# A graph layer's ramp: sums cleared at once, seven edge groups gathered from x, 49 neighbouring nodes per partition

## The diff under test

- `agg` is cleared in three pieces with no wait before them: blocks 0 to 7 on GpSimd, 8 to 29 on ScalarE (a broadcast copy of a zero row), 30 to 49 on VectorE. `agg_zero` counts three.
- RAW becomes 7, so seven groups are gathered from x, one behind the other.
- In the table stage, a partition holds 49 neighbouring nodes instead of every 128th, both in the loads from x and in the stores to the table.
- VectorE works out `inside` and `target` ahead of the moments instead of behind the last chunk.
- `dst` is loaded on ScalarE's queue; SyncE issues the store of the spare rows right behind the table's stores, and the loads of the small weights only after the table has landed.

```diff
--- before.py
+++ after.py
@@ -27,7 +27,8 @@
 CONSTS = 16
 EMPTY = 18
 SHARE = 17 * P
-RAW = 6
+RAW = 7
+CLEARED = (8, 30)
 DENSE_BLOCKS = (0, 3, 6, 9, 18, 47)
 DENSE_GAP = (1.25, 2.3)
 MERGE_CLAIMS = ((28, 12), (32, 16), (36, 20), (40, 24), (44, 28))
@@ -475,8 +476,7 @@
                 if not isinstance(v, int):
                     sp.sem_inc(gate_sp, 1)
 
-            sp.dma_start(dst_i[:, :], dst).then_inc(dst_in, 16)
-            x_v, table_v = (t.rearrange("(b p) d -> p b d", p=P) for t in (x, table))
+            x_v, table_v = (t.rearrange("(p b) d -> p b d", p=P) for t in (x, table))
             sp.dma_start(src_sb[:, :], src).then_inc(src_in, 16)
             for c in range(0, LC_N, 2):
                 s = slice(first_of[c], first_of[c + 1])
@@ -485,6 +485,9 @@
                 s = slice(first_of[c], first_of[c + 1])
                 sp.wait_ge(feat_ready, first_of[c + 1])
                 sp.dma_start(table_v[:, s, :], xs[:, s, :]).then_inc(table_out, 16)
+            sp.wait_ge(consts, CONSTS)
+            sp.dma_start(out[NP:NP + P, :], empty_row[:, 0:D]).then_inc(trash_out, 16)
+            sp.wait_ge(table_out, 16 * LC_N)
             sp.dma_start(ws_sb[:, :, :], w_self.rearrange("(k p) n -> p k n", p=P)).then_inc(small_in, 16)
             sp.dma_start(wn_sb[:, :, :], w_neigh.rearrange("(k p) n -> p k n", p=P)).then_inc(small_in, 16)
             sp.dma_start(bg_sb[:, :], b_gnn.broadcast_to([P, D])).then_inc(small_in, 16)
@@ -492,9 +495,6 @@
             sp.dma_start(br_sb[:, :], b_r.broadcast_to([P, NE])).then_inc(small_in, 16)
             sp.dma_start(gb_sb[:, 0, :], gamma).then_inc(small_in, 16)
             sp.dma_start(gb_sb[:, 1, :], beta).then_inc(small_in, 16)
-            sp.wait_ge(consts, CONSTS)
-            sp.dma_start(out[NP:NP + P, :], empty_row[:, 0:D]).then_inc(trash_out, 16)
-            sp.wait_ge(table_out, 16 * LC_N)
 
             def load_nodes(S, n, b):
                 s = S.slot(n, XF)
@@ -675,9 +675,7 @@
             for s in range(2 * (RAW - GS)):
                 pool.memset(rows[s][:, :, D:D + 1], 1.0).then_inc(ring_ones, 1)
 
-            def clear(lo, hi):
-                for b in range(lo, hi):
-                    pool.memset(agg[:, b, :], 0.0).then_inc(agg_zero, 1)
+            pool.memset(agg[:, 0:CLEARED[0], :], 0.0).then_inc(agg_zero, 1)
 
             def gather(t):
                 g, q = NG - 1 - t, t % GS
@@ -713,15 +711,10 @@
                                             bass.IndirectOffsetOnAxis(slots_at(main, n)[:, c:c + 1], 0)).then_inc(taken[i % MERGE_SEMS], 16)
 
 
-            cleared = NB + 1 - (LC_N - 2) * LC
-            clear(0, cleared)
             pool.wait_ge(src_in, 16)
             pool.wait_ge(ring_ones, 1 + 2 * (RAW - GS))
-            for c in range(LC_N - 2):
-                if c < RAW:
-                    gather(c)
-                pool.wait_ge(stats_ready, c + 2)
-                clear(cleared + c * LC, cleared + (c + 1) * LC)
+            for t in range(RAW):
+                gather(t)
             pool.wait_ge(table_out, 16 * LC_N)
             for t in range(END):
                 if RAW <= t < NG:
@@ -771,11 +764,14 @@
                 if not isinstance(v, int):
                     act.sem_inc(gate_act, 1)
 
-            x_v = x.rearrange("(b p) d -> p b d", p=P)
+            act.dma_start(dst_i[:, :], dst).then_inc(dst_in, 16)
+            x_v = x.rearrange("(p b) d -> p b d", p=P)
             for c in range(1, LC_N, 2):
                 s = slice(first_of[c], first_of[c + 1])
                 act.dma_start(xs[:, s, :], x_v[:, s, :]).then_inc(x_in[c], 16)
             act.wait_ge(consts, CONSTS)
+            lo, hi = CLEARED
+            act.copy(agg[:, lo:hi, :], empty_row[:, :].unsqueeze(1).broadcast_to([P, hi - lo, R])).then_inc(agg_zero, 1)
 
             def root_of(c):
                 lo, hi = first_of[c], first_of[c + 1]
@@ -1207,8 +1203,25 @@
                 return after
 
             dve.sem_inc(m_add, 1)
+            dve.memset(agg[:, CLEARED[1]:NB + 1, :], 0.0).then_inc(agg_zero, 1)
             dve.wait_ge(dst_in, 16)
             dve.tensor_copy(base_f, dst_i[0:1, :].rearrange("p (g t) -> p g t", t=GT)[:, :, 0]).then_inc(base_ready, 1)
+            dve.wait_ge(base_bc, 1)
+            dve.wait_ge(consts, CONSTS)
+            link(dve.tensor_copy(base_i[:, :], product_b[:, 0:NG]))
+
+
+            by_group = inside[:, :].rearrange("p (g t) -> p g t", t=GT)
+            link(dve.tensor_tensor(by_group, dst_i[:, :].rearrange("p (g t) -> p g t", t=GT),
+                                   base_i[:, :].unsqueeze(2).broadcast_to([P, NG, GT]), ALU.subtract))
+            dve.tensor_scalar(dst_i[:, :], dst_i[:, :], P - 1, None, ALU.bitwise_and)
+            link(dve.tensor_scalar(target[:, :], inside[:, :], float(P), None, ALU.is_lt))
+            link(dve.scalar_tensor_tensor(out=inside[:, :], in0=inside[:, :], scalar=0.0, in1=target[:, :],
+                                          op0=ALU.is_ge, op1=ALU.mult))
+            link(dve.scalar_tensor_tensor(out=target[:, :], in0=dst_i[:, :], scalar=1.0, in1=inside[:, :],
+                                          op0=ALU.add, op1=ALU.mult))
+            link(dve.tensor_scalar(target[:, :], target[:, :], -1.0, None, ALU.add))
+
             def moments_of(c):
                 lo, hi = first_of[c], first_of[c + 1]
                 dve.wait_ge(x_in[c], 16)
@@ -1259,23 +1272,8 @@
                                   target[:, g * GT:(g + 1) * GT].unsqueeze(2).broadcast_to([P, GT, P]),
                                   ALU.is_equal).then_inc(hot_ready, 1)
 
-            dve.wait_ge(base_bc, 1)
-            dve.wait_ge(consts, CONSTS)
-            link(dve.tensor_copy(base_i[:, :], product_b[:, 0:NG]))
-
-
-            by_group = inside[:, :].rearrange("p (g t) -> p g t", t=GT)
-            link(dve.tensor_tensor(by_group, dst_i[:, :].rearrange("p (g t) -> p g t", t=GT),
-                                   base_i[:, :].unsqueeze(2).broadcast_to([P, NG, GT]), ALU.subtract))
-            dve.tensor_scalar(dst_i[:, :], dst_i[:, :], P - 1, None, ALU.bitwise_and)
-            link(dve.tensor_scalar(target[:, :], inside[:, :], float(P), None, ALU.is_lt))
-            link(dve.scalar_tensor_tensor(out=inside[:, :], in0=inside[:, :], scalar=0.0, in1=target[:, :],
-                                          op0=ALU.is_ge, op1=ALU.mult))
             raw_scales(0)
             raw_scales(1)
-            link(dve.scalar_tensor_tensor(out=target[:, :], in0=dst_i[:, :], scalar=1.0, in1=inside[:, :],
-                                          op0=ALU.add, op1=ALU.mult))
-            link(dve.tensor_scalar(target[:, :], target[:, :], -1.0, None, ALU.add))
             one_hots(0)
             one_hots(1)
             down = reach[:, :, :].rearrange("o j e -> o (j e)")[:, 0:NG]
@@ -1285,7 +1283,7 @@
             link(dve.tensor_scalar(base_i[:, :], base_i[:, :], P - 1, None, ALU.bitwise_and))
             link(dve.tensor_scalar(in_second[:, :], base_i[:, :], iota_p[:, 0:1], None, ALU.is_gt))
             link(dve.tensor_scalar(in_first[:, :], in_second[:, :], -1.0, 1.0, ALU.mult, ALU.add))
-            dve.wait_ge(agg_zero, NB + 1)
+            dve.wait_ge(agg_zero, 3)
 
             def claims():
```

## The computation

```python
# x [6250, 256], src, dst [100000] (dst ascending)
f = layernorm(x)
agg = segment_sum(f[src], dst); deg = segment_sum(1, dst)
x = x + f @ W_self + (agg / max(deg, 1)) @ W_neigh + b
xn = layernorm(layernorm(x)) * gamma + beta        # the second one inside the expert layer
top2 of xn @ Wr + br, w = softmax over the two
x = x + sum over the chosen e of w_e * (gelu(xn @ W1[e] + b1[e]) @ W2[e] + b2[e])
```

## Where the time went without the edit

| what | us |
|---|---|
| median of 3 runs (lowest, highest) | 1282.73 (1279.85, 1288.03) |
| the profiled execution: its time, its span | 1287.98, 1286.1 |
| busy in the span: PE, VectorE, GpSimd, ScalarE | 1098.7, 860.2, 951.6, 427.4 |
| granted TensorE clock, share of full | 0.96 |

### One profiled run, no edit

One profiled execution on the slowest core, in us unless ns is written; L12 is line 12 of the kernel. 1 busy time (PEld: TensorE's weight loads), 2 busy tenths in 40 slices (PEclk: granted clock), 3 DMA queues, 4 the chain that ended last, 5 costly groups with the idle time before them and its releaser, 6 DMA issues.

```text
span 1286.1 us, 22195 instructions
## 1 busy us (share of the span) xinstructions
PE 1098.7 (85%) x6356; PEld 973.6 (76%) x6357; DVE 860.2 (67%) x2801; ACT 427.4 (33%) x804; POOL 951.6 (74%) x1027
## 2 busy tenths in 40 slices
PE   0277999999989789999997888987899887998987
PEld 0166888888877779898986777876788776877876
DVE  6775665767777567767876676755577764655447
ACT  4622232332434233443443334433333321311131
POOL 5857777777776777777777777777777777777774
PEclk9878999999999899999999999988999999999989
DMA  9869998876646556676666656656587669676666
GB/s 331 282 211 363 317 313 265 267 253 193 205 136 203 168 188 220 196 228 187 216 194 192 211 170 191 196 163 209 180 264 232 211 206 269 220 235 219 216 196 227
DMA packets 174489, 287.57 MB, mean 224 GB/s; under 512 B 25632, under 2 KB 105888, under 8 KB 174240
## 3 DMA queue, kind: packets, MB, share of 16 engines
q1 hardware_dynamic: 123232, 153.76, 36.4%
q0 software_dynamic: 45696, 124.88, 32.2%
q10 hardware_dynamic: 5440, 7.47, 1.7%
HBM read 228.81 MB, written 57.20 MB: 222 GB/s over the span
## 4 chain that ended last, share of the span: by engine, by line
PE 64%; DVE 11%; POOL 10%; issue 9%; DMA 3%; ACT 1%; SPq 1%; DVEq 1%; POOLq 0%; ACTq 0%
PE bank L965 21%; PE bank L1041 16%; PE bank L1067 9%; POOL ring L690 8%; PE bank L1075 6%; PE bank L953 3%; PE bank L994 3%; PE bank L996 2%; DVE heap L1469 1%; PE bank L1091 1%; DVE agg L1312 1%; DMA heap<-in_x 1%; PE bank L1102 1%; PE bank L1011 1%; POOL expert_rows L698 1%
## 5 line engine op out<-in xcount | busy, mean ns | idle before, releaser
L690 POOL DMA_INDIRECT ring<-feature_table,src_sb x760 | 745.3, 981 | 252.8 <-issue 218.1
L965 PE MATMUL bank<-ring,onehot 128*128 128x257 f32 x1552 | 398.6, 402 | 124.5 <-issue 63.5
L965 PEld LDWEIGHTS bank<-ring,onehot 128*128 128x128 f32 x1552 | 305.7, 201 | 185.5 <-issue 131.8
L867 ACT ACTIVATE heap<-heap 128x512 f32<-128x512 f32 x139 | 87.6, 630 | 330.6 <-DVE heap L1469 330.5
L1469 DVE TENSOR_TENSOR heap<-bank,b_sb 128x512 f32<-128x512 f32 x139 | 95.8, 689 | 145.3 <-PE bank L1041 77.3
L1067 PE MATMUL bank<-heap 128*128 x728 | 179.1, 390 | 11.8 <-DVE y_out L1478 6.1
L1041 PE MATMUL bank<-row_t,heap 128*128 128x128 f32 x1456 | 178.4, 276 | 0.6 <-DVE heap L1469 0.6
L1041 PEld LDWEIGHTS bank<-row_t,heap 128*128 128x128 f32 x1456 | 172.8, 193 | 2.1 <-issue 0.8
L1312 DVE SCALAR_TENSOR_TENSOR agg<-bank,in_first,agg 128x257 f32 x196 | 94.3, 481 | 118.3 <-PE bank L965 68.6
L1067 PEld LDWEIGHTS bank<-heap 128*128 128x128 f32 x728 | 135.2, 193 | 29.1 <-issue 12.8
L1258 DVE TENSOR_TENSOR onehot<-iota,target 128x512 f32<-128x512 f32 x196 | 134.1, 685 | 8.4 <-DVE xf L1329 5.5
(11 more groups left out here) (190 smaller groups left out, 1265.5 us busy)
## 6 DMA issues: line engine op xcount, KB each, us to landing
heap<-in_w SPq DMA_DIRECT2D x139, 512.0 KB, 5.1
expert_out<-empty_row SPq DMA_DIRECT2D x68, 256.0 KB
ring<-feature_table,src_sb POOLq DMA_INDIRECT x760
row<-expert_rows SPq DMA_DIRECT2D x91, 128.5 KB, 4.4
xf<-in_x SPq DMA_DIRECT2D x49, 128.0 KB
ff<-feature_table SPq DMA_DIRECT2D x49, 128.0 KB
expert_out<-inside SPq DMA_DIRECT2D x46, 128.0 KB
expert_out<-y_out SPq DMA_DIRECT2D x45, 128.0 KB
```

The lines of the kernel that those rows point to most:

```text
L690: pool.indirect_dma_start(group_row(t, i)[:, 0:D], None, x if t < RAW else table, bass.IndirectOffsetOnAxis(src_sb[:, k:k + 1], 0)).then_i ...
L867: act.activation(hid[s], hid[s], ACT.Gelu).then_inc(S.gelu, 1)
L965: last = pe.matmul(bank[t % 2][:, 0:D + 1], onehot[:, q, i, :], group_row(t, i), start=(i == 0), stop=(i == GT - 1))
```

## On the chip

New time over old: 0.988, so faster.

| | before | changed |
|---|---|---|
| median (lowest to highest), us | 1282.74 (1279.85 to 1288.03) | 1269.52 (1264.79 to 1274.06) |
| ratio, 95% interval | | 0.988, 0.9847 to 0.9913 |
| span of the profiled execution, us | 1286.1 | 1263.9 |
| VectorE busy in the first 76 us | 54.7 | 65.7 |
| PE busy in the first 76 us | 13.6 | 21.1 |

The gain is 13.2 us, 1.0%. The two profiled spans differ by 22.2 us, more than the medians do: the changed kernel's four times fall into 1264.8, 1265.9 and 1273.1, 1274.1, and the profile is one of the short ones. Measured once more beside other variants it had a ratio of 0.9903 (0.9872 to 0.9933) and a span of 1273.0 us. The first interval stands for a gain of 11 to 20 us, the second for 9 to 16; both allow 11 to 16.

A forecast was written before the change was run, and what follows sets the result against it. The ramp sets the pace through the first 90 us, then GpSimd's 760 gathers. Gains of 11 us on GpSimd and 7 on PE gave 7 to 11 us off 1282.7, a little lost to slack: 1273.5 us, 1264 to 1284.

The forecast's parts named there:

- main cause: GpSimd's gathers behind the ramp: a stream whose steady part starts earlier should end nearly as much earlier; 7 to 11 us off.
- VectorE's 6 us wait goes, and group 2's moments start near 48, which brings PE's groups and the claims about 7 us earlier.: VectorE in the ramp: without the 6.03 us wait, moments start near 48 instead of 55.72; PE and claims about 7 us earlier.
- ScalarE's and VectorE's clears put ScalarE's busy run, at 19.44 us, back by 1.5.: Start of the ramp: some 5 us of added clearing on each engine may put ScalarE's busy run back by 1.5 us.
- The arithmetic on dst falls mostly in the wait for the first chunk of x.: VectorE at the start: its table arithmetic, about 5 us, falls mostly in the wait for the first x chunk.
- A seventh group from x lets the table gathers start near 50, and the stalled one waits for an older group.: GpSimd in the ramp: first table gather near 50, stalled one near 65, next about 79 instead of 90.08; 11 us on GpSimd.
- slack further on: GpSimd behind the ramp: a little of the 7 to 11 us gain is lost again to slack; no separate size given.
- The 7 KB pieces: no row shows that they speed the copies up; I count nothing.: Copies in the table stage: whether 7 KB pieces per partition speed them up no row shows; counted as nothing.
- It ends slower if 28 gathers crowd the loads and the table comes late.: First 43 us: crowded loads and stores plus ScalarE's clear bring the table 15 us late, about 1290 us; slower 0.07.

## Afterwards

### Why the prediction was right, and where its sum was off

The prediction was 1273.5 us, 1264 to 1284; 1269.5 was measured. The direction and the main cause held, and the gain was 13.2 us where 9.2 had been summed. The main cause is an earlier start of GpSimd's steady stream of gathers, by 13.7 us.

**The main cause.** Behind its ramp the kernel runs at the pace of GpSimd: some 760 gathers from the table, 0.98 us each with 0.3 us between them, and its other indirect transfers. The change starts that steady stream earlier. The gather of group 11, which stands behind GpSimd's last long wait in the ramp both before and after, starts at 76.4 us instead of 90.1, 13.7 us earlier, and the kernel ends 13.2 us earlier. Over twelve other measurements, of one trace and one ratio each, the time followed that start about one for one:

| gather 11 starts earlier by, us | time lower by, us (from the ratio) | what was run |
|---|---|---|
| 4.7 | 4.0 | the clears alone |
| 9.5 | 10.5 | changed, six raw groups |
| 8.8 | 9.6 | changed, old layout |
| 12.9 | 12.4 | changed, again |
| 15.4 | 18.3 | changed, 48 copies moved from VectorE to GpSimd |

The rest lie within 3.5 us of the rule too, the layout alone (0.3 earlier, 3.1 slower) farthest off. So it holds to a few us, not to one: behind 200 us GpSimd still waits 10 to 20 us for PE in all, and how much varies from run to run (12.4 us in the changed kernel's first profile, 20.1 in that of the kernel before). PE is the busier engine, 85% of the span against 74%; that GpSimd sets the pace is read from its few waits, with its 0.3 us gaps counted as its own time. No run made the gathers themselves cheaper to show it.

**Where the 13.7 us come from.** By the parts of the change: the clears put up front in the kernel before brought 4.7 us. From there to the changed kernel with six raw groups, that is with the new layout, the early arithmetic and the moved small loads, gather 11 comes another 4.8 us earlier (85.4 to 80.6), and it is mostly the layout: the old one put back into the whole change costs 4.1 to 4.9 us, while the place of the arithmetic costs under 1. The moved loads were not run alone. The seventh raw group brings 3.4 to 4.2.

By the two traces: group 2's moments, the claims and the product of group 4 all start 8.5 us earlier. Then the products of groups 4 and 5 take 1.2 us less. And group 11's gather starts 0.3 us behind group 7's product instead of 4.3, as group 10 no longer stalls ahead of it; with six raw groups it is 4.3 again. That is 4.0 us. Before, then after:

```profile
75.26 6.64 PE L965 MATMUL bank<-rows,onehot 128*128 128x257 f32 x16 [0.83 <-DVE agg L1312]
...
82.17 3.64 PE L965 MATMUL bank<-ring,onehot 128*128 128x257 f32 x16
```

```profile
66.75 5.47 PE L961 MATMUL bank<-rows,onehot 128*128 128x257 f32 x16 [0.83 <-DVE agg L1310]
...
74.23 1.90 PE L961 MATMUL bank<-ring,onehot 128*128 128x257 f32 x8
```

The 1.2 us are TensorE's clock, which the prediction does not price. PE had stood nearly idle for over 6 us ahead of group 4's product both times, and the granted clock was at 0.50, the lower of its two levels (1.2 of 2.4 GHz). It was back at full some 3 us into these products in the changed kernel (at 70 us), and some 6 us into them before (at 81). In the changed kernel's second trace it was back some 5 us into them, and gather 11 started at 77.15 instead of 76.41.

**"VectorE's 6 us wait goes, and group 2's moments start near 48, which brings PE's groups and the claims about 7 us earlier."** Right: the wait for the last clear of 6.03 us is gone, the moments start at 47.2, and the claims come 8.5 us earlier.

**"ScalarE's and VectorE's clears put ScalarE's busy run, at 19.44 us, back by 1.5."** Right in size: it starts at 20.58, 1.1 us later. But ScalarE waits for VectorE there, 1.42 us, and not for its own clear.

**"The arithmetic on dst falls mostly in the wait for the first chunk of x."** Wrong, though it cost nothing. With the arithmetic put late again, VectorE waited only 1.58 us for that chunk, as its clear had run until 6.4. With the arithmetic first, ScalarE's first normalization starts at 17.4 us, and with the arithmetic behind the table chunks at 12.65, yet gather 11 and the ratio (0.9903) are the same. VectorE is busy 65.7 of the first 76 us; what counts is how much work and waiting it has up to the claims, not in what order. Moving the claims ahead changed nothing either (0.9898), while taking 3 us of one-element copies off VectorE started gather 11 at 74.66 and gave 0.9857; its interval (0.9831 to 0.9883) overlaps those of the changed kernel, so the gain in time is likely but not settled.

**"A seventh group from x lets the table gathers start near 50, and the stalled one waits for an older group."** Right. The first table gather started at 51.55, held not by the table, which had landed by 48.1, but by group 0's product, whose buffer it takes. The gathers forecast for 65 and 79 us (groups 10 and 11) started at 67.1 and 76.4. The forecast gave 11 us at the second of them, 7 of which PE's groups come earlier too, so 4 are for the seventh group itself; measured were 13.7, with 8.5 and 1.2 at PE and 4.0 for the group. It then took off some for slack further on, of which little was lost. So the gain came out at 13.2 us instead of 9.2: each term held in kind, and those at PE were larger.

**"The 7 KB pieces: no row shows that they speed the copies up; I count nothing."** Right on the rate, and still the layout mattered: without it gather 11 comes 4.1 to 4.9 us later. Issuing loads holds up the queue of the engine that does it: ScalarE spent 11.6 us on four loads in 1 KB rows, 2.2 us in 7 KB rows, and the change had given it a clear of 4.9 us to do behind them. With the old layout and all x loads issued by SyncE instead, in 1 KB rows at 360 GB/s where the new layout had 405 (20 to 30 us), the first normalization, group 0's product and, within 0.5 to 1.2 us, gather 11 were back where the changed kernel has them, and so was the ratio (0.9903, though its interval reaches 0.9925, so this rests on the trace). A row of before did show the long issue:

```profile
0.81 7.95 ACTq L777 DMA_DIRECT2D heap<-in_x  x4
```

It cost nothing there, as ScalarE had nothing else to do, and the layout alone gained nothing (1.0024). The prediction priced the clear, as 5 us, and did not ask when ScalarE would be free to begin it. With the old layout it began at 14.2 us, ScalarE's run started at 24.4 where 1.5 us behind 19.44 had been forecast, and the ratio was 0.9925, a quarter to a third of the gain less. So that the forecast of the ramp held is in this part luck: the layout, counted at nothing, kept ScalarE free.

**"It ends slower if 28 gathers crowd the loads and the table comes late."** It did not come to that. The 28 gathers were over at 42.4 us, and the table had landed by 48.1. With the old layout, 28 packed gathers and the loads on SyncE, SyncE was past its wait for the table at 51.2, just before the first table gather, and nothing was lost.

### What to carry to other kernels

Find the stream that sets the steady pace, and the one instruction at which it first runs without a long wait; price a change to the ramp by how much earlier that instruction starts. Where the long wait moves from one instruction to another, compare one that stands behind it in both kernels. Before giving an idle engine work at the start, look at what its queue still issues: here loads in 1 KB rows held ScalarE up for 2 to 3 us each. And where one engine is busy nearly all through a ramp, as VectorE here, moving its work about within the ramp brought nothing; only work taken off it brought that instruction forward.

### What the runs showed of the hardware

- Four loads of x (three of 896 KB, one of 512 KB) took the issuing queue 7.95 to 11.63 us on ScalarE in rows of 1 KB, and 2.13 to 2.37 us in rows of up to 7 KB. On SyncE all eight loads of x in 1 KB rows took 17.99 us.
- A cast of 196 elements on one partition took VectorE 3.21 us while GpSimd cleared 7710 columns, 0.42 us in the kernel before, where it again ended 0.1 us behind GpSimd's clears, and 0.18 to 0.32 us with no clear beside it.
- 48 one-element casts took GpSimd 6.86 to 7.26 us in three runs, VectorE 2.98 us: 0.14 to 0.15 against 0.06 us each.
- Clearing 5140 columns took VectorE 4.34 us, 5654 columns took ScalarE 4.91 us, and 7710 columns took GpSimd 6.51 us: 0.84 to 0.87 ns a column on all three by these rows.
- The products of two groups (16 matmuls) took 3.64 us at full granted clock (from 82.17 us in the kernel before), and 6.64 us where the granted clock was at 0.50 for the first 6 us or so (from 75.26 us, with PE nearly idle for 6.5 us ahead of them).
